# Merged query-key weights and row-wise value projection in a macaron block (feed-forward, attention with convolved values, feed-forward)

### What is the reference?

```python
x = x + 0.5 * ffn(layernorm(x))            # +-1 weights: 128 -> 512 -> 512 -> 128
x = x + attn(layernorm(x))
x = x + 0.5 * ffn(layernorm(x))

def attn(x):                               # b, s, d = 8, 256, 128
    q, k, v = split(x @ W_qkv + b_qkv, 3)
    scores = where(tril, einsum('bid,bjd->bij', q, k) / sqrt(d), -inf)
    A = softmax(scores)
    w0, w1, w2 = W_vconv.T                 # three taps per feature
    C = w0 * v_prev + w1 * v + w2 * v_next # rows j-1, j, j+1, zero outside
    out = einsum('bij,bjc->bic', A, C)
    return out - diagonal(A)[:, :, None] * (w2 * v_next)
```

### Which lines change?

Before the jobs, TensorE transposes the three projection weights; a per-feature constant (bias minus the column's sum, over 128) is added to them; one matmul makes a merged matrix `qk_mix` of query and key weights (the scale goes in when it is copied) and a transpose turns the value weights back as `wv`. The normalized input is copied with 1.0 added, and since its rows sum to zero ahead of that, the product with the shifted weights holds the biases. Scores are then `mixed_t` against `xt_attn`, with one projection in place of two. The values are projected with rows on partitions (two 128x128 matmuls), and six DMAs inside SBUF make copies moved by one row up and one row down. GpSimd multiplies by tap rows spread over partitions and writes the convolved values straight into `conv_next`. The transposes of the convolved values and their copy are gone.

```diff
+            def shift_rows(job):                       # SyncE
+                a, n = job[0] - ATTN, job[1]
+                sp.wait_ge(v_ready[a], n + 1)
+                sp.dma_start(v_above[a][1:P - 1], v_rows[a][0:P - 2]).then_inc(shifted[a], 16)
+                sp.dma_start(v_below[a][1:P - 1], v_rows[a][2:P]).then_inc(shifted[a], 16)
+                sp.dma_start(v_above[a][P - 1:P], v_rows[a][P - 2:P - 1]).then_inc(shifted[a], 16)
+                sp.dma_start(v_above[a][0:1, 1], v_rows[a][P - 1:P, 0]).then_inc(shifted[a], 16)
+                sp.dma_start(v_below[a][0:1], v_rows[a][1:2]).then_inc(shifted[a], 16)
+                sp.dma_start(v_below[a][P - 1:P, 0], v_rows[a][0:1, 1]).then_inc(shifted[a], 16)
...
+            shift_rows(attn(0))
+            shift_rows(attn(1))
+            with sp.Fori(LOOP_FROM, LOOP_TO) as t:
+                shift_rows(attn(t - 2))
+                store_added(ffn2(t - 4))
+            shift_rows(attn(B - 2))
+            shift_rows(attn(B - 1))
...
             def conv_values(job):                      # GpSimd
-                pool.wait_ge(v_ready[a], n + 1)
-                for shift, (dst, tap) in enumerate(((prev_t, tap_prev), (mid_t, tap_mid), (next_t, neg_tap_next[:]))):
-                    nc.gpsimd.tensor_tensor(dst[a][:], v_t[a][:, shift:shift + S], tap.to_broadcast([P, S]),
+                pool.wait_ge(shifted[a], 96 * (n + 1))
+                if after_first(n):
+                    pool.wait_ge(attn_out_done[a], n)
+                for src, dst, tap in ((v_above[a][:], prev[a][:], 0), (v_rows[a][:], mid[a][:], 1),
+                                      (v_below[a][:], conv_next[a][:, T:2 * T], 2)):
+                    nc.gpsimd.tensor_tensor(dst, src, tap_rows[:, tap:tap + 1].to_broadcast([P, T, D]),
                                             ALU.mult).then_inc(taps_done[a], 1)
...
             def copy_xt(job):                          # ScalarE
-                nc.scalar.copy(xt_attn[a][:], ps_attn[a][:, 1, 0:S]).then_inc(xt_attn_ready[a], 1)
+                nc.scalar.activation(xt_attn[a][:], ps_attn[a][:, 1, 0:S], ACT.Copy, bias=1.0).then_inc(xt_attn_ready[a], 1)
...
-            def copy_conv_next(job):
-                a, n = job[0] - ATTN, job[1]
-                act.wait_ge(conv_next_done[a], n + 1)
-                nc.scalar.copy(conv_next[a][:], ps_attn[a][:, 0]).then_inc(conv_next_ready[a], 1)
...
+            def shift_projections():
+                act.wait_ge(proj_shift_ready, 1)
+                for i in range(3):
+                    nc.scalar.activation(proj_t[:, i], ps_attn[0][:, 0, i * P:(i + 1) * P], ACT.Identity,
+                                         bias=proj_shift[:, i:i + 1]).then_inc(weights_t_ready, 1)
+            def copy_mix():
+                act.wait_ge(mix_done, 1)
+                nc.scalar.activation(qk_mix[:], ps_attn[0][:, 1, 0:D], ACT.Copy, scale=ATTN_SCALE).then_inc(mix_ready, 1)
+                nc.scalar.copy(wv[:], ps_attn[0][:, 1, D:2 * D]).then_inc(wv_ready, 1)
+            def copy_taps():
+                act.wait_ge(rows_done, 1)
+                nc.scalar.copy(tap_rows[:], ps_attn[1][:, 0, 0:3 * P].rearrange("p (m d) -> p m d", d=D)).then_inc(taps_ready, 1)
...
-                nc.tensor.matmul(ps_attn[a][:, 1, 0:S], wqkv[:, 1], xt_attn[a][:], start=True, stop=True)
-                nc.tensor.matmul(ps_attn[a][:, 1, S:2 * S], wqkv[:, 2], xt_attn[a][:], start=True, stop=True).then_inc(kv_done[a], 1)
+                for i in range(T):
+                    last = nc.tensor.matmul(ps_attn[a][:, 1, S + i * D:S + (i + 1) * D], xt_attn[a][:, i * P:(i + 1) * P], wv[:],
+                                            start=True, stop=True)
...
-                nc.tensor.matmul(ps_attn[a][:, 0, 0:S], wqkv[:, 0], xt_attn[a][:], start=True, stop=True).then_inc(q_done[a], 1)
+                nc.tensor.matmul(ps_attn[a][:, 0, 0:S], qk_mix[:], xt_attn[a][:], start=True, stop=True).then_inc(mixed_done[a], 1)
...
-            def transpose_conv(job):
-                a, n = job[0] - ATTN, job[1]
-                pe.wait_ge(conv_ready[a], n + 1)
-                for m, src in enumerate((conv_t, next_t)):
-                    for i in range(T):
-                        last = nc.tensor.transpose(ps_attn[a][:, 0, (T * m + i) * P:(T * m + i + 1) * P],
-                                                   src[a][:, i * P:(i + 1) * P], ident[:])
-                last.then_inc(conv_next_done[a], 1)
...
             def attend(job):
-                pe.wait_ge(conv_next_ready[a], n + 1)
+                pe.wait_ge(conv_ready[a], n + 1)
...
             layer2_half(ffn1(0), 0)
+            transpose_projections()
             layer2_half(ffn1(0), 1)
             layer2_half(ffn1(1), 0)
+            mix_projections()
+            spread_taps()
```

More of the change, by code:

```diff
@@ L79, in macaron_kernel @@
         cols = sb("cols", [P, 6], F32)
-        bias_q, bias_k, bias_v = (cols[:, i:i + 1] for i in range(3))
         tap_prev, tap_mid, tap_next = (cols[:, i:i + 1] for i in range(3, 6))
         neg_tap_next = sb("neg_tap_next", [P, 1], F32)
-        scaled_bias_q = sb("scaled_bias_q", [P, 1], F32)
+        tap_rows = sb("tap_rows", [P, 3, D], F32)
+        proj_sums = sb("proj_sums", [P, 3], F32)
+        proj_gaps = sb("proj_gaps", [P, 3], F32)
+        proj_shift = sb("proj_shift", [P, 3], F32)
+        proj_t = sb("proj_t", [P, 3, D], F32)
+        qk_mix = sb("qk_mix", [P, D], F32)
+        wv = sb("wv", [P, D], F32)
         s_cols = sb("s_cols", [P, 3], F32)
@@ L114, in macaron_kernel @@
         xt_attn = per_slot("xt_attn", [P, S], F32)
[L115 to L119, removed]
+        mixed_t = per_slot("mixed_t", [P, S], F32)
+        v_rows = per_slot("v_rows", [P, T, D], F32)
+        v_above, v_below = per_slot("v_above", [P, T, D], F32), per_slot("v_below", [P, T, D], F32)
+        mid, prev, prev_mid = (per_slot(name, [P, T, D], F32) for name in ("mid", "prev", "prev_mid"))
         conv_next = per_slot("conv_next", [P, 2 * T, D], F32)
@@ L148, in macaron_kernel @@
         scal_ready, fac_ready = sem("scal_ready"), sem("fac_ready")
+        proj_t_done, proj_step, proj_shift_ready = sem("proj_t_done"), sem("proj_step"), sem("proj_shift_ready")
+        weights_t_ready, mix_done, mix_ready = sem("weights_t_ready"), sem("mix_done"), sem("mix_ready")
+        rows_done, taps_ready, wv_ready = sem("rows_done"), sem("taps_ready"), sem("wv_ready")
         w0_step, w0_ready, w1_ready, w2_ready = sem("w0_step"), sem("w0_ready"), sem("w1_ready"), sem("w2_ready")
@@ L170, in macaron_kernel @@
         xt_attn_ready = per_slot_sem("xt_attn_ready")
-        q_done, kv_done = per_slot_sem("q_done"), per_slot_sem("kv_done")
-        q_ready, k_ready, v_ready = per_slot_sem("q_ready"), per_slot_sem("k_ready"), per_slot_sem("v_ready")
+        mixed_done, v_done = per_slot_sem("mixed_done"), per_slot_sem("v_done")
+        mixed_ready, v_ready = per_slot_sem("mixed_ready"), per_slot_sem("v_ready")
+        shifted = per_slot_sem("shifted")
         taps_done = per_slot_sem("taps_done")
-        pm_done, conv_ready = per_slot_sem("pm_done"), per_slot_sem("conv_ready")
+        prev_mid_done, conv_ready = per_slot_sem("prev_mid_done"), per_slot_sem("conv_ready")
         scores_done = per_slot_sem("scores_done")
@@ L181, in macaron_kernel @@
         diag_added = per_slot_sem("diag_added")
-        conv_next_done, conv_next_ready = per_slot_sem("conv_next_done"), per_slot_sem("conv_next_ready")
         prob_t_done, prob_t_ready = per_slot_sem("prob_t_done"), per_slot_sem("prob_t_ready")
@@ L222, in _, with store_added @@
             load_x(3)
[L224 to L228, removed]
+            def shift_rows(job):
[7 more added lines that the diff above has]
+                sp.dma_start(v_below[a][P - 1:P, 0], v_rows[a][0:1, 1]).then_inc(shifted[a], 16)
+            def store_added(job):
+                slot, n, b = job
                 sp.wait_ge(added[slot], n + 1)
                 store(b)
+            shift_rows(attn(0))
[5 more added lines that the diff above has]
+            shift_rows(attn(B - 1))
+            for b in range(B - 4, B):
+                store_added(ffn2(b))
             sp.wait_ge(stored, 16 * B)
@@ L239, in _ @@
             for a in range(2):
-                nc.gpsimd.memset(v_t[a][:, 0:1], 0.0).then_inc(consts_step, 1)
-                nc.gpsimd.memset(v_t[a][:, S + 1:S + 2], 0.0).then_inc(consts_step, 1)
+                nc.gpsimd.memset(v_above[a][:], 0.0).then_inc(consts_step, 1)
+                nc.gpsimd.memset(v_below[a][:], 0.0).then_inc(consts_step, 1)
             pool.wait_ge(consts_step, 7)
@@ L258, in conv_values @@
                 a, n = job[0] - ATTN, job[1]
-                pool.wait_ge(v_ready[a], n + 1)
-                for shift, (dst, tap) in enumerate(((prev_t, tap_prev), (mid_t, tap_mid), (next_t, neg_tap_next[:]))):
```

(132 more changed lines are left out.)

### Where does the old version spend its time?

How to read it: one execution, slowest core, us unless ns; L and a number is a source line. 1 busy time by engine, 2 the same in 40 slices (tenths; PEclk the granted TensorE clock), 3 DMA queues, 4 the chain that set the end, 5 groups by cost and what they waited for, 6 DMA issues and landing times.

```text
span 138.6 us, 3244 instructions
## 1 busy us (share of the span) xinstructions
PE 127.4 (92%) x1141; PEld 107.7 (78%) x1141; DVE 106.7 (77%) x348; ACT 70.0 (51%) x162; POOL 61.5 (44%) x121
## 2 busy tenths in 40 slices
PE   6769999989999999899989999899899999869981
PEld 2247878877799879788879878888799899758871
DVE  2868659699899689958998689948889489894561
ACT  3334334574583645546382655645572695452340
POOL 3832012862963195116903294307607895620000
PEclk9968999999999999999999999999999999999998
DMA  2860000000000000100001000100010001001002
GB/s 78 222 193 0 0 5 2 0 0 5 0 0 2 7 0 0 40 5 0 0 5 33 0 0 0 38 0 0 0 38 5 0 0 38 0 5 40 0 5 76
DMA packets 6060, 2.91 MB, mean 21 GB/s; under 512 B 1056, under 2 KB 6048, under 8 KB 6048
## 3 DMA queue, kind: packets, MB, share of 16 engines
q1 hardware_dynamic: 6048, 2.76, 7.1%
HBM read 1.71 MB, written 1.05 MB: 20 GB/s over the span
## 4 chain that ended last, share of the span: by engine, by line
PE 59%; DVE 27%; issue 4%; ACT 3%; DMA 2%; POOL 1%; SPq 1%; DVEq 0%
PE ps_ffn L761 14%; PE ps_ffn L762 14%; DVE xn L504 9%; PE ps_ffn L748 4%; PE ps_ffn L772 4%; PE ps_ffn L749 4%; DVE h_lo L517 4%; PE ps_ffn L773 4%; ACT h_hi L340 3%; PE ps_attn L779 3%; PE ps_attn L780 2%; PE ps_attn L819 2%; DVE x_sb L529 2%; DMA s_cols<-in_scalars 2%; DVE ln_stats L493 2%
## 5 line engine op out<-in xcount | busy, mean ns | idle before, releaser
L761 PE MATMUL ps_ffn<-h_hi,w 128*128 128x256 f16 x256 | 57.5, 273 | 0.0
L762 PE MATMUL ps_ffn<-h_lo,w 128*128 128x256 f16 x256 | 57.5, 273 | 0.0
L517 DVE SCALAR_TENSOR_TENSOR h_lo<-ps_ffn,h_hi 128x512 f16<-128x512 f32 x64 | 42.3, 682 | 16.0 <-ACT h_hi L340 15.9
L340 ACT ACTIVATE h_hi<-ps_ffn 128x512 f16<-128x512 f32 x64 | 36.6, 597 | 31.3 <-PE ps_ffn L762 23.0
L762 PEld LDWEIGHTS ps_ffn<-h_lo,w 128*128 128x128 f16 x256 | 25.1, 98 | 4.5
L761 PEld LDWEIGHTS ps_ffn<-h_hi,w 128*128 128x128 f16 x256 | 25.1, 98 | 3.7 <-DVE h_lo L517 0.7
L504 DVE TENSOR_SCALAR xn<-x_sb,ln_mv,ln_rstd 128x128 f32<-128x128 f32 (+1 forms) x48 | 21.7, 494 | 1.4 <-POOL ln_rstd L254 1.4
L252 POOL TENSOR_TENSOR ln_var<-ln_mv,eps 128x2 f32<-128x2 f32 x24 | 4.9, 204 | 37.4 <-DVE ln_mv L496 37.4
L748 PE MATMUL ps_ffn<-xt_hi,w 128*128 128x256 f16 x64 | 16.4, 284 | 3.1 <-DVE x_sb L529 1.8
L772 PE MATMUL ps_ffn<-w,h_hi 128*128 128x128 f16 x128 | 16.1, 219 | 1.8 <-DVE h_lo L517 1.6
L254 POOL TENSOR_TENSOR ln_rstd<-ln_var,neg_half 128x2 f32<-128x2 f32 x24 | 16.8, 698 | 1.9
(11 more groups left out here) (74 smaller groups left out, 188.6 us busy)
## 6 DMA issues: line engine op xcount, KB each, us to landing
out_y<-x_sb SPq DMA_DIRECT2D x8, 128.0 KB, 1.8
x_sb<-in_x SPq DMA_DIRECT2D x1, 512.0 KB, 4.9
x_sb<-in_x SPq DMA_DIRECT2D x2, 128.0 KB, 2.4
k_u<-in_k SPq DMA_DIRECT2D x1, 256.0 KB, 3.4
x_sb<-in_x SPq DMA_DIRECT2D x1, 256.0 KB, 3.7
wqkv<-in_w_qkv SPq DMA_DIRECT2D x1, 192.0 KB, 3.5
k_u<-in_k SPq DMA_DIRECT2D x1, 128.0 KB, 3.3
k_u<-in_k SPq DMA_DIRECT2D x1, 64.0 KB, 2.8
```

What stands on the lines that cost most here:

```text
L340: nc.scalar.activation(hi[s][:, HALF * half:HALF * half + HALF], ps_ffn[s][:, half], ACT.Relu).then_inc(ready[s], 1)
L517: nc.vector.scalar_tensor_tensor(out=lo[s][:, blocks], in0=ps_ffn[s][:, half], scalar=0.0, in1=hi[s][:, blocks], op0=ALU.max, op1=ALU.subt ...
L761: nc.tensor.matmul(dst, w, h1_hi[s][:, j], start=(j == 0), stop=False)
L762: last = nc.tensor.matmul(dst, w, h1_lo[s][:, j], start=False, stop=(j == FB - 1))
```

### What were the times without the change?

| quantity | value |
|---|---|
| median time of the kernel | 140.79 us |
| span of the profiled execution | 138.6 us |
| TensorE matmul busy | 127.4 us (92%) |
| VectorE busy | 106.7 us (77%) |
| ScalarE busy | 70.0 us (51%) |
| GpSimd busy | 61.5 us (44%) |
| TensorE share of the chain that ended last | 59% |
| VectorE share of that chain | 27% |
| start of k and v projection, successive jobs | 33.75, 46.00, 61.65, 77.06, 92.46, 106.58, 109.84 us |
| one ScalarE pass from PSUM with a bias, 128x256 f32 (line 359) | 0.49 us |

### What was predicted before the run?

TensorE was taken as nearly always busy in the loop, carrying most of the chain. Terms: -3.7 + 2.0 + 2.8 + 1.0 = +2.1 us, slower; predicted 142.3 us, range 138.0 to 145.5.

### Did it help?

The kernel now needs 14.4% more time.

The changed kernel takes 161.27 us (159.30 to 163.63, 4 runs) against 140.69 us (139.13 to 140.82). The ratio is 1.144, 95% interval 1.134 to 1.154: slower by 14%, where a loss of 1.6 us was forecast. Two of the four runs (162.00 and 163.63 us) were in a slower state and are left out of the ratio; the other two took 159.30 and 160.54 us. The profiled execution has a span of 156.7 us, 18.1 us longer than before.

The account below looks back on a forecast made before the run.

Parts of the forecast that it names:

- The step that failed: In the loop, GpSimd starts the convolution some 2 us after the value copy anyway, with slack behind, so little is lost.
- The forecast's own lag: Value copy to shifted values: six DMAs issued in series at about 0.4 us each, 1.8 us to landing, about 4.2 us.
- First job: Convolution starts right away there; the next attention job's deviation queues behind it, delaying a normalization on the chain: about +2 us.
- End: Last two jobs: GpSimd works without a gap to the diagonal sum; the shift delays it and the residual: +2.8 us.
- 1 us regained: At the end, some 1 us taken off the 4.2 us shift, besides 0.4 us for values projected first.
- Ramp: Before the jobs, merged weights add three ScalarE passes and more copies while ScalarE feeds TensorE: about +1 us.
- The saving: Per job, k projection and four transposes leave the chain, 0.87 us; 0.75 us taken for five loop jobs: -3.7 us.

### Why was the prediction wrong?

The direction was right and the size wrong by more than a factor of ten: +1.6 us forecast, +20.6 us measured. The forecast's terms add up to +2.1 us, which is 142.9 us and not the 142.3 us stated; for the 0.6 us between them it has no term. Against these terms the profile has +2.9 us in the loop (-3.7 booked), +8.2 us in the first two intervals (+2 booked), +6.8 us at the end (+2.8 booked) and +0.2 us up to the first value copy (+1 booked), 18.1 us of span in all.

- **Main cause.** The row shift by six DMAs puts 5.4 to 5.6 us between the end of the value copy and the start of the convolution in seven jobs and 6.6 us in the last, on a path that sets the time. Taking the DMAs away, and with them the shift itself, brings 161.27 down to 136.92 us; adding the same six DMAs to the otherwise unchanged old kernel, with the convolution waiting for them, brings 140.6 up to 160.1 us. Each of the two alone accounts for the loss.
- **The step that failed: that in the loop little is lost, since GpSimd starts the convolution some 2 us after the value copy anyway and has slack behind it.** That is the idle time of one engine within one iteration. But the loop closes: convolution, then (by GpSimd's order) the reciprocal deviation of the next attention job, its normalization, its transposes, the attention product, half a feed-forward layer, three ScalarE passes, and the next value copy. With the lag in it that ring takes 15.8 us, while everything else in the iteration would have allowed 14.65 us (measured without the DMAs). So the full iterations gained nothing where 3.7 us had been booked; from the third value copy to the seventh the kernel lost 2.9 us. Computing the deviation ahead of the convolution, with all DMAs kept, brought the iterations to 14.9 us and the total to 150.9 us. An estimate from these numbers: without the lag the ring is 15.8 - 5.4 = 10.4 us long, so in a full iteration a lag of up to 14.65 - 10.4, a little over 4.2 us, stays hidden, and what goes beyond it counts in full. The forecast's own lag, 4.2 us, stood just at that edge; the real one stood past it.
- **The lag itself was mis-sized, 4.2 us against 5.4 us.** The forecast took the 0.39 us issue of the 128 KB store for all six. The small DMAs took 0.55 to 0.59 us each on the queue and the two large ones 0.8 us, 4.1 us for the six, and the last landed 1.7 us after its issue began. Dropping only the four small ones cut the lag to 3.4 us, the iterations to 14.65 to 14.8 us and the total to 145.5 us.
- **First job: +2 us forecast.** The first two intervals between value copies lost 8.2 us: the short iterations at the start, 10.3 and 12.4 us, became about as long as the ring (15.2 and 15.8 us); being shorter, they had less room to hide a lag in than a full one. The wait also emptied TensorE (busy 1.07 of 4 us) and its granted clock then was 0.66 of full over 10 us, a mix of its two levels, 1.2 and 2.4 GHz, where it had been 1.00. The forecast held no term for the clock. The Trainium skill, "TensorE: Matmul & The Clock Gate", section "What's actually happening", has the half-rate state as what TensorE falls to when it idles; the trace agrees, with 0.50 from 36 to 42 us, right behind the idle stretch, and 1.00 there once the DMAs are gone. What the clock alone cost was not separated; 10 us at 0.66 are at most some 3.4 us of TensorE at full speed, by an estimate from that row.
- **End: +2.8 us forecast, +6.8 us measured.** The two last jobs' groups of DMAs stand one behind the other on the one queue; the second group starts 1.3 us after its copy has ended and lands 5.2 us later. The forecast shifted GpSimd's work by one lag and also counted 1 us regained, which did not come: the residual behind the diagonal sum is 6.0 us later after the seventh copy than before (15.0 against 9.0 us). TensorE idles 3.9 us around it, and its granted clock is 0.83 over 134 to 144 us; the forecast had no term for that either. Of the 6.8 us, 1.0 us remains without the DMAs; where it comes from was not tried.
- **Ramp: +1 us forecast for making the merged weights; it was there, and then mostly gone.** The first feed-forward result is added to the residual at 19.65 us instead of 18.67 us in the chains of the two kernels. The first value copy is only 0.2 us later; the k projection and its copy, which no longer stand ahead of it, are the likely reason.
- **The saving: the number right, its parts not.** 0.75 us per iteration had been booked, out of 0.43 us for the k projection and 0.44 us for the four transposes; without the DMAs an iteration takes 14.65 instead of 15.4 us. But with the weights merged and all transposes kept it takes 14.5 us. So the merging brought all of the saving, more than the 0.43 us of its projection, and the row-wise values, without the transposes and even without their shift, added nothing to it; that the sum agreed was luck. Merging alone, with the old value path, gives 135.8 us against 140.6 us (ratio 0.971, 0.959 to 0.983): the half of the change that needs no DMA is worth about 3%, and the other half costs all of it and more.

### What carries over to other kernels?

Before a latency is added to a pipelined loop, walk from it through every engine's fixed order until the same instruction of the next iteration is reached, and compare that ring with the iteration, in short iterations at the start and end too; idle time beside an instruction is no measure of it. Count DMAs before bytes: rows too few to matter still cost one issue each, in series on their queue. An exchange in one engine's order can take a latency off the ring without making it shorter.

### What did the runs show of the hardware?

- Issuing took longer on the queue for the shift DMAs than for the store: about 0.8 us for 126 KB over 126 partitions (0.98 us for the very first), 0.55 to 0.59 us for 0.5 or 1 KB of one partition, against 0.39 to 0.43 us for the 128 KB store over 128 partitions. Why was not tried. The Trainium skill, "DMA: Bandwidth & Descriptors", section "Anatomy of one DMA — SWDGE (gpsimd) path", gives about 50 ns for the sequencer's dispatch and about 2 us fixed per DMA on GpSimd's path; these DMAs go out on SyncE's, and there the trace has 0.55 us and more between two issues and 1.7 us from the start of the last issue to its landing.
- GpSimd's tap product takes 0.75 us in the mean with the taps read as a row tile of 128 values repeated twice, and 0.61 us with one value per partition; the convolution grew from 3.4 to 3.8 us. The layout of the values differs between the two as well, and which of the two makes the difference was not tried.
- Twice in the changed kernel TensorE had little to do, and each time its granted clock fell to half behind it: it was busy 1.07 of the 4 us from 30 us on, and the clock was 0.50 from 36 to 42 us; it was idle from 133.6 to 137.5 us, and the clock was 0.50 from 138 to 140 us.
